# A four-layer graph network on one core: one dynamic address for each quad or group of picks

**Profiler page.** The page is one execution under the profiler, slowest core; times in us unless marked ns, Lnnn a source line. Parts: engine busy times, 40 slices in busy tenths (PEclk is TensorE's granted clock), DMA queues, the critical chain, the costliest instruction groups (busy, mean ns, idle before and its releaser), DMA issues. The chain is left out here.

```text
span 5644.0 us, 104606 instructions
## 1 busy us (share of the span) xinstructions
PE 4248.0 (75%) x20702; PEld 3012.5 (53%) x20703; DVE 3464.8 (61%) x11450; ACT 2394.0 (42%) x5908; POOL 3489.3 (62%) x3294
## 2 busy tenths in 40 slices
PE   1899488777777436666599999995566688888887
PEld 0888455444545225555466777764455444444444
DVE  3999257676776268787623333335666567777776
ACT  0999345555555234444333333321221143444433
POOL 2777588756788826346552223446557677777776
PEclk9999798787877558888899999997667799999998
DMA  3999446655555335555454444435666344444445
GB/s 66 313 328 331 138 105 154 146 134 137 141 134 129 83 92 160 143 156 146 133 136 122 128 123 126 129 104 123 132 128 129 76 115 122 122 118 116 118 111 102
DMA packets 949405, 783.04 MB, mean 139 GB/s; under 512 B 86768, under 2 KB 805645, under 8 KB 948974
## 3 DMA queue, kind: packets, MB, share of 16 engines
q1 hardware_dynamic: 795038, 568.31, 35.3%
q0 software_dynamic: 139104, 197.12, 16.4%
q10 hardware_dynamic: 14832, 13.51, 1.2%
HBM read 430.30 MB, written 359.82 MB: 140 GB/s over the span
## 5 line engine op out<-in xcount | busy, mean ns | idle before, releaser
L875 PE MATMUL relate_pm<-relate_mk,const_Wrel 128*128 128x512 f32 x1616 | 757.4, 624 | 80.3 <-DVE relate_mk L781 80.3
L1400 POOL DMA_INDIRECT norm_ring<-t_h,const_gidx x391 | 386.2, 988 | 628.9 <-PE norm_sums L1471 466.9
L1581 POOL DMA_INDIRECT attend_ring<-t_nodeq,const_qidx x392 | 626.8, 1599 | 119.5 <-issue 119.2
L1400 POOL DMA_INDIRECT weigh_ring<-t_h,const_gidx x391 | 383.2, 980 | 385.1 <-PE weigh_sums L1471 171.7
L738 POOL DMA_INDIRECT relate_got<-t_state,relate_gi x416 | 478.3, 1150 | 146.5 <-issue 123.7
L1400 POOL DMA_INDIRECT close_ring<-t_mix,const_gidx x391 | 398.8, 1020 | 267.3 <-issue 105.8
L875 PEld LDWEIGHTS relate_pm<-relate_mk,const_Wrel 128*128 128x128 f32 x1616 | 316.8, 202 | 451.7 <-issue 300.2
L1565 POOL DMA_INDIRECT attend_ring<-t_node,const_gidx x392 | 403.4, 1029 | 235.9 <-issue 112.2
L781 DVE SCALAR_TENSOR_TENSOR relate_mk<-relate_marks,relate_ehT 128x512 f32<-128x512 uint8 x808 | 500.4, 687 | 61.1 <-ACT relate_ehT L838 42.5
L750 POOL DMA_INDIRECT t_sums<-relate_row,relate_si x392 | 437.8, 1117 | 123.1 <-issue 118.6
L1471 PE MATMUL close_sums<-close_ring,close_pick 128*128 x1568 | 314.5, 382 | 165.9 <-DVE close_pick L1431 118.8
(11 more groups left out here) (297 smaller groups left out, 10013.4 us busy)
## 6 DMA issues: line engine op xcount, KB each, us to landing
t_node<-enter_hp SPq DMA_DIRECT2D x97, 512.0 KB
t_state<-close_xo SPq DMA_DIRECT2D x97, 260.0 KB
relate_x<-t_state SPq DMA_DIRECT2D x97, 260.0 KB
t_sums<-const_zeros SPq DMA_DIRECT2D x97, 258.0 KB
relate_ag<-t_sums SPq DMA_DIRECT2D x97, 258.0 KB
enter_x<-in_x_dram SPq DMA_DIRECT2D x97, 256.0 KB
t_xb<-enter_xb SPq DMA_DIRECT2D x97, 256.0 KB, 3.4
t_nodeq<-enter_hq SPq DMA_DIRECT2D x97, 256.0 KB
```

Of the source, the lines that this page charges most:

```text
L875: te.matmul(self.pm[g.half % len(self.pm)][:, :], self.c["Wrel"][:, r, :], self.mk[:, r % self.MK], start=r == 0, stop=r == self.R - 1).th ...
L1400: pl.indirect_dma_start(out=self.ring[:, (t % RING) * D:(t % RING + 1) * D], out_offset=None, in_=self.table[:, :], in_offset=bass.Indirec ...
L1581: pl.indirect_dma_start(out=self.ring[:, (t % RING) * 2 * D + D:(t % RING + 1) * 2 * D], out_offset=None, in_=self.side_table[:, :], in_of ...
```

**Starting point.**

- time, median of 3 runs: 5646.73 us (5642.9 to 5655.19)
- profiled execution: 5645.72 us, its span 5644.0 us
- attend, 640 to 2010 us: PE busy 977.18, DVE 848.88, POOL 1026.34 us, granted clock 0.76
- weigh, 2060 to 2775 us: PE busy 456.38, DVE 550.38, POOL 383.24 us, granted clock 0.83
- norm, 2775 to 3830 us: PE busy 1002.72, DVE 336.86, POOL 386.21 us, granted clock 0.98
- close, 3830 to 4435 us: PE busy 357.19, DVE 376.93, POOL 396.95 us, granted clock 0.68

**Reference program.**

```python
# attend: L0
h = jax.nn.relu(_ln(x @ W1 + b1, g1, bt1))
ef = jnp.concatenate([h_src, h[col]], axis=1)
edge_weights = jax.nn.sigmoid(jax.nn.relu(ef @ We1 + be1) @ We2 + be2)[:, 0]
aggr = jax.ops.segment_sum(edge_weights[:, None] * h_src, col, num_segments=n)
gate = jax.nn.sigmoid(jnp.concatenate([h, aggr], axis=-1) @ Wg + bg)
h_new = gate * aggr + (1.0 - gate) * h
...
# weigh: L1
msg = x[src] * edge_weight[:, None]
agg = jax.ops.segment_sum(msg, dst, num_segments=num_nodes)
agg = agg / deg[:, None]
return x + alpha * (agg @ W.T + b)
...
# norm and close: the two convolutions of L2
msg_sum = jax.ops.segment_sum(x[src], dst, num_segments=n)
agg = msg_sum / jnp.maximum(deg, 1.0)[:, None]
return agg @ Wl + x @ Wr + b
```

**Modification.** The three places that addressed with a register now form one dynamic slice (a quad's rows of the ring, or a group's eight columns) and take their operands from it at fixed distances. Weigh's copy, its drain, its wait and its tile are gone: the eight picks read their scalars from `const_near` at a dynamic place. Attend's loop takes over after three unrolled laps in place of four (15 + 10 rounded up to 32 blocks, 15 + 8 to 24).

```diff
--- before.py
+++ after.py
@@ -1372,7 +1372,6 @@
         self.ph, self.c, self.table, self.weighted = ph, c, table, weighted
         self.ring = ph.sb("ring", [P, RING * D]) if ring else None
         self.pick = ph.sb("pick", [P, SPAN, P])
-        self.near = ph.sb("near", [P, 2, SPAN]) if weighted else None
         self.sums = ph.ps("sums", (P, 4 * GROUP))
         self.gathered = ph.sems("gathered", 8)
         self.passed = ph.sem("passed")
@@ -1413,24 +1412,19 @@
         if not isinstance(i, int):
             column = self.within(dve.snap(column), (SLICES - 1) * SPAN, "the first step of a group")
         half_span = SPAN // 2
-        if self.weighted:
-            if not isinstance(i, int):
-                dve.wait_ge(self.pick_done, i * 2)
-            dve.tensor_copy(self.near[:, :, :], self.c["near"][:, :, bass.ds(column, SPAN)])
-            dve.drain()
+        near = self.c["near"][:, :, bass.ds(column, SPAN)]
         for half in range(2):
             if not isinstance(i, int):
                 dve.wait_ge(self.half_done, i * 2 + (half - 1))
             lo = half * half_span
             if self.weighted:
                 for k in range(lo, lo + half_span):
-                    last = dve.tensor_scalar(self.pick[:, k], self.c["iota"][:, :], self.near[:, 0, k:k + 1],
-                                             self.near[:, 1, k:k + 1], ALU.is_equal, ALU.mult)
+                    last = dve.tensor_scalar(self.pick[:, k], self.c["iota"][:, :], near[:, 0, k:k + 1],
+                                             near[:, 1, k:k + 1], ALU.is_equal, ALU.mult)
             else:
-                near = self.c["near"][:, 0, bass.ds(column + lo, half_span)]
                 last = dve.tensor_tensor(self.pick[:, lo:lo + half_span],
                                          self.c["iota"][:, :].unsqueeze(1).to_broadcast([P, half_span, P]),
-                                         near.unsqueeze(2).to_broadcast([P, half_span, P]), ALU.is_equal)
+                                         near[:, 0, lo:lo + half_span].unsqueeze(2).to_broadcast([P, half_span, P]), ALU.is_equal)
             last.then_inc(self.pick_done, 1)
 
     def within(self, value, most, why):
@@ -1586,36 +1580,36 @@
             pl.wait_ge(self.added[(k - 1) % 4], 16 * Q * ((k - 1) // 4 + 1))
             pl.sem_inc(self.rows_done, 1)
 
-    def places(self, k):
+    def rows(self, k):
 
 
         g = k * -1 + (EG - 1)
-        return (g % self.QUADS) * (Q * 2 * D)
+        at = (g % self.QUADS) * (Q * 2 * D)
+        return self.ring[:, bass.ds(at, Q * 2 * D)].rearrange("p (q w) -> p q w", w=2 * D)
 
     def score_quad(self, dve, k):
 
-        at = self.places(k)
+        rows = self.rows(k)
         if not isinstance(k, int):
             dve.wait_ge(self.score_done, k)
         dve.wait_ge(self.rows_done, k + 1)
         if not isinstance(k, int):
             dve.wait_ge(self.att_done, k)
         for q in range(Q):
-            last = dve.scalar_tensor_tensor(self.z[:, q], self.ring[:, bass.ds(at + (q * 2 + 1) * D, D)], 0.0, self.c["We2"][:, :], ALU.max, ALU.mult,
+            last = dve.scalar_tensor_tensor(self.z[:, q], rows[:, q, D:2 * D], 0.0, self.c["We2"][:, :], ALU.max, ALU.mult,
                                             accum_out=self.score[:, q:q + 1])
         last.then_inc(self.score_done, 1)
 
     def scale_quad(self, act, k):
 
-        at = self.places(k)
+        scaled = self.rows(k)
         if not isinstance(k, int):
             act.wait_ge(self.quad_done, k)
         act.wait_ge(self.score_done, k + 1)
         act.activation(self.att[:, :], self.score[:, :], ACT.Sigmoid, bias=self.c["be2"][:, 0:1]).then_inc(self.att_done, 1)
         act.wait_ge(self.att_done, k + 1)
         for q in range(Q):
-            rows = self.ring[:, bass.ds(at + q * 2 * D, D)]
-            last = act.activation(rows, rows, ACT.Copy, scale=self.att[:, q:q + 1])
+            last = act.activation(scaled[:, q, 0:D], scaled[:, q, 0:D], ACT.Copy, scale=self.att[:, q:q + 1])
         last.then_inc(self.quad_done, 1)
 
     def quads_wanted(self, eng, i):
@@ -1831,7 +1825,7 @@
                     done(sp, r1_done, g)
                     xo_stored.store(sp, s["r1"], xo, g)
                     h1_stored.store(sp, s["h1"], h1, g)
-            laps(sp, body, DEPTH, 10)
+            laps(sp, body, DEPTH, 8)
             xo_stored.end(sp)
             h1_stored.end(sp)
 
@@ -1881,7 +1875,7 @@
                     k = g.slot(8)
                     done(dve, h1_done, g)
                     dve.tensor_tensor(xo[:, k], xo[:, k], h1[:, g.slot(4)], ALU.add).then_inc(r1_done, 1)
-            laps(dve, body, DEPTH, 10)
+            laps(dve, body, DEPTH, 8)
             dve.wait_ge(m.half_done, 2 * SLICES)
             dve.tensor_scalar(c["rdt"][:, :], m.degrees[:, 0:ET], 1.0, None, ALU.max)
             dve.drain()
@@ -1925,7 +1919,7 @@
                     h1_stored.drained(act, g)
                     normed(h1[:, g.slot(4)], xo[:, g.slot(8)], 0, g.slot(8) // 4, g.slot(4) * Q, 1,
                            ACT.Relu).then_inc(h1_done, 1)
-            laps(act, body, DEPTH, 10)
+            laps(act, body, DEPTH, 8)
 
         @block.tensor
         def _(te):
@@ -1965,7 +1959,7 @@
                     for q in range(Q):
                         last = te.transpose(pgt[:, q * P:(q + 1) * P], gT[:, q * P:(q + 1) * P], c["ident"][:, :])
                     last.then_inc(gt_done, 1)
-            laps(te, body, DEPTH, 10)
+            laps(te, body, DEPTH, 8)
 
 
 def weigh_layer(nc, a, c, s):
```

**Effect.** The kernel now needs 0.53% more time.

| | before | after |
|---|---|---|
| median | 5646.27 us (13 runs) | 5674.57 us (13 runs) |
| ratio | | 1.0053, 95% interval 1.0039 to 1.0067 |
| span of the profiled execution | 5644.0 us | 5690.5 us |
| attend, first gather to weigh's first gather | 1451.2 us | 1471.7 us |
| weigh, the same way | 709.8 us | 727.1 us |

The change made the kernel 28 us slower, where 28 us faster were forecast. The profiled execution after took 5693.87 us, 19 us more than the median of its kernel, so its stages are read with care; the experiments give each stage again.

The account below looks back on a forecast made before the run. It took VectorE as the engine behind in weigh, GpSimd as setting attend and TensorE as bounding norm. Weigh 20, attend 5 and close 3 us sum to 28 us, 5646.7 to about 5619 us, range 5585 to 5650.

Parts of the forecast that it names:

- That the copy is worth 0.32 us of VectorE in each group and about 20 us of weigh: Weigh: removing the copy ahead of the picks saves 0.32 us in 58 of 98 groups, 19 us, taken as 20.
- That the eight picks share one address and keep their pace: Weigh: the picks' dynamic scalar operands share one address, so their own pace should stay; no cost counted.
- That attend and close win 5 and 3 us by shared addresses: Attend: shared address shortens pauses of picks and scores, mostly hidden behind GpSimd, 5 us; close 3 us at the same rate.
- That attend's earlier loop removes code, not work, and is worth nothing: Attend: the loop's earlier start removes code, not work; given nothing.
- The way to the other side: Weigh's picks: address register work not running ahead, 0.07 us per pick, 55 us less the 20 won, 5680 us; slower 0.11.

Follow-up runs that it names:

- the kernel with the fixed place: Kernel before without weigh's copy, drain and wait, the eight picks reading scalars at one fixed place of the edge data, no run-time address: 5620.36 us, ratio 0.9957.

**Why the prediction was wrong.**

The change drops a copy of eight columns of edge data ahead of weigh's eight picks, lets the picks read their scalars at a dynamic place, writes attend's, norm's and close's addresses as one shared slice, and starts attend's loop a lap earlier. Forecast were 28 us less; measured were 28 us more, 5646.27 to 5674.57 us, ratio 1.0053 (1.0039 to 1.0067).

**The main cause is weigh's picks.** That part of the change alone made the kernel slower, 5643.23 to 5667.01 us (ratio 1.0036, 1.0023 to 1.0048), and weigh 709.8 to 726.8 us; in the whole change weigh takes 727.1 us. One address operation of 69 ns in each group became eight of 93 ns. They cost more than the copy that they replace.

How much more depends on where VectorE's loop of weigh lies in its program. In both kernels it is fetched anew at each lap. Moved by drains of VectorE that run once (64 in the kernel before, 28 in the changed one) it stays loaded, and the kernel before took 5617.49 us and the changed one 5624.40, weigh 675.7 and 683.5 us. So 8 of weigh's 17 us are the addresses less the copy by themselves; the other 9 appear only where the loop is fetched. The pauses at the jump back are not longer: the nine of weigh add up to 33.8 us before and 33.7 us after. What grew is the idle time ahead of the operation that follows the picks: in the changed kernel 40.0 us with the loop fetched and 21.5 us with the loop loaded, in the kernel before 9.5 and 10.0 us. In one lap of the changed kernel a block was fetched at 259.3 us of weigh, and this operation started at 260.1 us after 1.24 us of idle time; six other laps show the same. That a sequencer which no longer runs ahead shows the fetches inside a lap too is read from such times; no run tests it.

- *That the copy is worth 0.32 us of VectorE in each group and about 20 us of weigh*: right, and slightly low. With addresses and copy both, weigh took 750.4 us, and without the copy 726.8, that is 23.6 us. With the loop not fetched anew, weigh took 674.2 us with the copy and 646.6 us with neither copy nor address (all groups reading the first one's columns), that is 27.6 us.
- *That the eight picks share one address and keep their pace*, which put the price of the addresses at nothing: this step failed. They keep their pace (starts 257 ns apart before and after), but they share nothing: the program holds one address operation for each pick, 776 in the trace. Picks with addresses against picks without cost 750.4 - 709.8 = 40.6 us with the copy in place, and 683.5 - 646.6 = 36.9 us without it. The cost is not in the picks but around them. The eight operations follow one another every 169 ns and keep the sequencer busy for 8 x 169 ns = 1.35 us. Before, it passed the picks at once and did what comes next, the end of the inner loop, the load of the next block's number of groups and the next wait, behind 2.14 us of picks. That load started 0.91 us after the first pick of its group (median of 85) and now starts 1.88 us after it; in all four kernels with an address for each pick it was 1.86 to 1.88 us, in the four without 0.89 to 0.91. So the operation behind the picks is often not ready when they end. With the loop loaded, VectorE was idle ahead of the first pick and of the operation after the picks for 26.3 + 21.5 = 47.8 us with the addresses and for 4.0 + 9.7 = 13.7 us with neither copy nor address; these 34 us are most of the 36.9.
- *That attend and close win 5 and 3 us by shared addresses*: failed for the same reason. The scores have 388 address operations before and after, the other picks 582, with the same medians of 57 and 67 ns. Norm and close took 1038.2 and 622.8 us before, 1039.3 and 624.6 us after.
- *That attend's earlier loop removes code, not work, and is worth nothing*: this step failed too, though nothing of its gain is left in the whole change. It moves weigh's loop in VectorE's program by 592 instructions, from 4651 to 4059. The kernel with everything of the change but weigh's part took 5618.54 us, 25 us less than before, and all of it in weigh (35.6 us less in the traces, the other stages together 7 us more), whose code is the same. In the kernel before, weigh's loop of 327 instructions lies over four blocks of 128 and is fetched anew at each lap, with VectorE idle for 3.4 to 4.1 us; moved, it lies over three and stays. The kernel before with nothing but 64 drains in front, run once, took 5617.49 us against 5642.69. In the whole change this gain is gone again: the address operations lengthen the loop from 327 to 367 instructions, it lies over four blocks and is fetched at each lap. With 28 drains in front of it the changed kernel took 5624.40 us, 18 us less than the kernel before.
- *The way to the other side*, register work that does not run ahead, 0.07 us for each pick and 5680 us in all, named the mechanism and came within 6 us, the latter partly by luck. It priced the addresses at 55 us, where 37 to 41 were measured, and the copy at 20, where it was 24 to 28; that makes 35 us in weigh, where 17 were measured, and 11 us of the measured 28 lie elsewhere and have no cause yet.

So: the copy's removal -24 to -28 us, the addresses +37 to +41 us; the loop's place would have given 34 to 36 us in weigh with the copy, 44 with the addresses, and gave nothing, as the loop lies over four blocks before and after. Weigh accounts for 17 of the 28 us. The rest is not settled. In the one trace attend is 20 us longer, but over seven other kernels, five with attend's old code and two with the new, it took 1451.2 to 1460.8 us, so the 1471.7 us look like scatter. Relate, with the same code in all, took 1186.7 us before and 1195.5 us after; its own loop on VectorE was moved too, but nothing was run on that alone, and in the five other kernels in which that loop is fetched anew relate took 1188.7 to 1196.2 us.

On the pauses the Trainium skill agrees in kind: in "Runtime: NRT & Kernel Launch", section "Instruction fetch mechanics", a taken branch whose target is outside the loaded window forces a fetch before execution goes on, and the instruction memory of most engines is 32 KiB, 512 instructions. The page has refills of 16 KiB and calls crossing a boundary mostly hidden; here the fetches on one instruction queue (q14) are of 8192 bytes and only those on another (q8) of 16384, a loop over four blocks of 8192 bytes did not stay, and the pauses at the jump back, 3.3 to 4.4 us, are on the path.

On the addresses the Trainium skill, in "Perfetto Trace Analysis", section "Per-engine timelines", puts the semaphore wait of an operation of the sequencer into the sequencer, and that of a VectorE operation into a queue behind it. In the changed program the picks' wait for TensorE stands at the address operation of each half's first pick as well as at the pick, before it stood at the pick alone. By that page the sequencer now stops there; no run here separates this from the time of the operations themselves.

**What to carry to other kernels.**

A dynamic slice written once is not an address computed once: count the register operations in the trace or in the built program, and weigh them against a small copy to a fixed place, which lets the sequencer run ahead (here the copy was worth 24 to 28 us and saved addresses worth 37 to 41). Before a difference of half a per cent is put down to an edit, look for a pause at the head of each lap and count the instruction fetches in the stage, because code added or removed anywhere ahead of a loop can move it across a block boundary. Where a loop is just short enough to stay, moving it may be worth more than the edit: here 64 idle instructions won 25 us.

**What the runs showed of the hardware.**

- A loop of VectorE stayed loaded when it lay over three blocks of 8192 bytes (295 to 367 instructions), and was fetched at each lap when it lay over four (327 to 391); eight kernels and two loops fit this with one offset, which was fitted and is not seen in a trace. The pause at each of weigh's nine jumps back was 3.3 to 4.4 us, 33.8 us in all before, and a loop that was fetched made weigh's 98 blocks 34 us longer with the copy (709.8 against 675.7) and 43.6 us longer with the addresses (727.1 against 683.5).
- An address operation for a pick with two dynamic scalars takes 93 ns and the next follows after 169 ns; picks that start every 257 ns hide it, but the load that comes behind them starts 0.97 us later (1.88 against 0.91 us after the first pick).
- Fewer fetches were not faster everywhere. In the kernel with the fixed place relate's loop stayed too, 38 fetches against 137 or 138, and relate took 1215.2 us against 1186.7 to 1196.2 in the others. Its node values differ, and this was not followed up.
